# Rows of ones in the packed keys of two attentions: DMA copies replaced by memsets of VectorE and GpSimd

## The chip, the cores and the metric

The kernel is one launch on the 8 cores of one Trainium2 chip. Each core computes one of 8 parts of the work. The metric is the device time of the slowest core in microseconds (us), as the median of several executions.

## What is computed

The input is x, 4 sequences of 512 tokens with 256 channels, and a context of 1601 tokens with 128 channels. Four residual layers follow each other:

```
x = x + L0_xattn(layernorm(x), ctx)    # causal self attention + cross attention on ctx, 16 heads of 16
x = x + L0_ffn(layernorm(x))           # two local-attention blocks with window 128, GELU feed-forward
x = x + L1_xattn(layernorm(x), ctx)    # cross attention on ctx, 16 heads of 16
x = x + L1_ffn(layernorm(x))           # mixture of 8 experts, two of them per token, with capacity
```

An attention is softmax(q k^T / 4) v in each head. The change touches only how one constant operand of the first and the third layer is written.

## The kernel before, in words

The program runs phase after phase; an all-engine barrier ends each block. The phase `first` holds the causal self attention (512 keys) and the cross attention (1601 keys) of layer L0, the phase `last` holds the cross attention ("late") of L1. Each of the two has a block written by `prepare` and then a block written by `attend`.

Operands of the scores. Queries and keys are split into three bf16 parts, and the parts are laid out as rows of the packed operands `qpack` and `kpack` (128 partitions x 16 heads x tokens, bf16), so that one matmul over 112 rows (`ROWS`, L824) gives the score. Sixteen further rows (`MAX_ROW`: 96 in even heads, 48 in odd heads) carry in `qpack` the negated maximum of each query, in parts, and in `kpack` the number 1, so that the same matmul subtracts the maximum. These ones are what the change is about. `pair_row` says where a part goes: in an even head rows 0 to 95, in an odd head 64 to 111 for the first three parts (LEAD) and 0 to 47 for the others (REST). The parts reach `kpack` and `qpack` through DRAM: they are spilled (L260) and brought back by the DMAs of `pack` (L197).

`prepare`, in order of what depends on what: VectorE takes the statistics of the layer norm (L149, L152); GpSimd turns them into `rstd` (L305, L307); VectorE then writes the normalized activations `xn` with four TENSOR_SCALAR instructions (`normalize`, L298), one per 128 tokens. TensorE needs all four (`xn_done`) and the weights, transposes xn (L498), ScalarE evicts the transposes (L472), and TensorE makes queries and keys (L511). Each 512 (or 401) columns of them are a unit: ScalarE writes its first part (L228), VectorE the remainder (L237), ScalarE the second part (L247), GpSimd the third (L255), SyncE spills all three (L260). In `first` the values of the self attention (L315) and transposes of the context (L493) lie between the units. At the end SyncE waits for the spills (L423 or L427), and the block's barrier comes. Each engine works through its own queue in the order in which the program is written.

On GpSimd, directly behind `rstd`, stands `setup["pool"]`: it memsets 32 rows of head 0 of each `kpack` to 1.0 in bf16 (L927), then zeroes `wo` (L929) and `bv` (L931) and writes the ones column of the values (L934, L984). On SyncE `setup["ones"]` waits for L927 and issues, for each attention, two DMAs that copy these ones from SBUF to SBUF: into the seven other even heads (L922) and into the eight odd heads (L923). In `attend`, TensorE waits for `ones_in` once, before the first score matmul (L818).

Of the kernel before, what the change touches and what calls it, by code (L numbers as in the profile page):

```python
# [22 lines left out]
F32 = mybir.dt.float32  # L23
# [9 lines left out]
H, D = 16, 16  # L33
# [10 lines left out]
MAX_ROW = (96, 48)  # L44
# [4 lines left out]
RING_BANKS = [0, 2]  # L49
MAXES = 4  # L50
EARLY_LOOKS = 12
OWN_BANKS = [0, 1, 2, 3]
LAG = 2
PROBS = 10
# [238 lines left out]
def normalize(nc, dve, pool_done, src, xn, stats, mv, rstd, ln_done, xn_done):  # L293

    layernorm_stats(nc, dve, src, stats, mv, ln_done, 0)
    dve.wait_ge(pool_done, 1)
    for t in range(NT):
        nc.vector.tensor_scalar(xn[:, t], src(t), mv[:, t, 0:1], rstd[:, t:t + 1], ALU.subtract, ALU.mult) \  # L298
          .then_inc(xn_done, 1)
# [29 lines left out]
def prepare(nc, k, ph, ps, x_b, a, attentions, cross, ctxT, setup):  # L329
# [5 lines left out]
    with Phase(nc, f"{ph.name}_prep") as own:  # L335
# [5 lines left out]
        weights, loads = {}, []  # L341
# [53 lines left out]
        with nc.Block() as block:  # L395
            @block.sync
            def _(sp):
                with nc.allow_non_contiguous_dma(reason="bias columns"):
                    for name, dst, src in loads:
                        sp.dma_start(dst[:], src).then_inc(weights_in[name], 16)  # L400
                    if cross is not None:
                        full = (context.KT - 1) * P
                        sp.dma_start(ctx_tok[:, 0:context.KT - 1, :], a["ctx_512"][0, 0:full, :]
                                     .rearrange("(k p) c -> p k c", p=P)).then_inc(ctx_in, 16)
                        sp.dma_start(ctx_tok[0:TC - full, context.KT - 1, :], a["ctx_512"][0, full:TC, :]) \
                          .then_inc(ctx_in, 16)
                        setup["context_loads"](sp)
                keys_stored = [it for it, _, _ in attentions if it.keys_stored]
                for it in keys_stored:
                    pack(sp, it, "k", 0, LEAD)  # L410

                setup["ones"](sp)
                last_unit = {}
                for job in in_order:
                    last_unit[by_name[job[1]], job[0], job[2]] = unit_of[job]
                tasks = list(last_unit)
                now = [task for task in tasks if task[0] is attentions[0][0] and task[2] == 0]
                at_once = max(last_unit[task] for task in now)
                for u in range(len(units)):
                    split.spill(sp, u)  # L420
                    if u == min(at_once + 2, len(units) - 1):
                        for v in range(max(0, at_once - split.ring + 1), at_once + 1):
                            sp.wait_ge(*split.spilled_by(v))  # L423
                        for it, kind, c in now:
                            pack(sp, it, kind, c, LEAD)
                for u in range(max(0, len(units) - split.ring), len(units)):
                    sp.wait_ge(*split.spilled_by(u))  # L427
                first = now + [(it, "k", 0) for it in keys_stored]
                then = [task for task in [(it, "k", 1) for it in keys_stored] + tasks if task not in now]
                setup["packs"] = [(*task, REST) for task in first] + [(*task, rows) for c in range(len(then)) for task in [then[c]]  # L430
                                                                      for rows in (LEAD, REST)]
# [10 lines left out]
            @block.vector  # L442
            def _(dve):
                normalize(nc, dve, rstd_done, lambda t: x_b[:, t, :], xn, stats, mv, rstd, ln_done, xn_done)
                for job, who in order:
                    if who != "dve":
                        continue
                    dve.wait_ge(*jobs.made_at(job))
                    split.remainder(dve, unit_of[job], jobs.bank(job)).then_inc(jobs.taken["dve"], 1)
# [66 lines left out]
def attend(nc, k, ph, ps, attentions, x_b, wo, bo, setup, ctxT=None, beside=()):  # L516
# [82 lines left out]
    with nc.Block() as block:  # L599
# [189 lines left out]
        def _(pe):  # L789
# [19 lines left out]
            def score(s, m):  # L809
                n, kt = steps[s]  # L810
                it, g = groups[n]
                i = HG * s + m
                at, rows = it.ktiles[kt]
                q0 = first_query(n, kt)
                if s == 0 and m == 0:
                    pe.wait_ge(setup["ones_in"], 32 * len(attentions))
                if kt == 0 and m == 0:
                    for kind in "qk":  # L818
                        pe.wait_ge(it.packed[kind, g // 2, REST], PACKED[REST])
                    pe.wait_ge(m_in[n % 2], 16 * HG * (n // 2 + 1))  # L820
                if i >= S2_RING:
                    pe.wait_ge(exp_done, i - S2_RING + 1)
                out = ps[0:rows, SCORE_BANK + i % S2_RING, :]
                ins = nc.tensor.matmul(out[:, q0:T], it.kpack[0:ROWS, g * HG + m, at:at + rows],  # L824
                                       it.qpack[0:ROWS, g * HG + m, q0:T], start=True, stop=not it.causal)
                if it.causal:
                    ins = nc.tensor.matmul(out[:, q0:q0 + P], k["identb"][:], k["q_from_k"][:], start=False, stop=True)  # L827
                ins.then_inc(s2_mm, 1)
# [70 lines left out]

def projection_setup(nc, ph, attentions, wo, bo, wo_src, bo_src, bv_srcs):  # L900

    zeroed, one_head, wo_in, bo_in, ones_in, bv_in = (
        ph.sem(s) for s in ("zeroed", "one_head", "wo_in", "bo_in", "ones_in", "bv_in"))
    bv = [ph.sb(f"bv{n}", [P, NG]) for n in range(len(bv_srcs))]

    def loads(sp):
# [7 lines left out]
                for j, rows in enumerate([src.rearrange("(g j d) -> j d g", j=HG, d=D)[j] for j in range(HG)]):  # L914
                    sp.dma_start(dst[32 * j:32 * j + D, :], rows).then_inc(bv_in, 16)

    def ones(sp):
        for n, it in enumerate(attentions):
            sp.wait_ge(one_head, n + 1)
            even, odd = MAX_ROW  # L920
            ones = it.kpack[even:even + D, 0:1, 0:it.nk]
            sp.dma_start(it.kpack[even:even + D, 2:H:2, 0:it.nk], ones.to_broadcast([D, H // 2 - 1, it.nk])).then_inc(ones_in, 16)  # L922
            sp.dma_start(it.kpack[odd:odd + D, 1:H:2, 0:it.nk], ones.to_broadcast([D, H // 2, it.nk])).then_inc(ones_in, 16)  # L923

    def pool(pool):
        for it in attentions:
            nc.gpsimd.memset(it.kpack[MAX_ROW[0]:MAX_ROW[0] + 32, 0, :], 1.0).then_inc(one_head, 1)  # L927
        pool.wait_ge(one_head, len(attentions))
        nc.gpsimd.memset(wo[:], 0.0).then_inc(zeroed, 1)  # L929
        for dst in bv:  # L930
            nc.gpsimd.memset(dst[:], 0.0).then_inc(zeroed, 1)  # L931
        pool.wait_ge(zeroed, 1 + len(bv))
        for it in attentions:
            nc.gpsimd.memset(it.vals[:, :, :, D:D + 1], 1.0)  # L934

    def pool_later(pool):
        pool.wait_ge(bv_in, 16 * HG * len(bv))
        if len(bv) > 1:
            nc.gpsimd.tensor_tensor(bv[0][:], bv[0][:], bv[1][:], ALU.add)

    return {"loads": loads, "ones": ones, "pool": pool, "pool_later": pool_later, "wo_in": wo_in, "bo_in": bo_in, "ones_in": ones_in,
            "bv": bv[0]}


def weights_of(layer, names):
# [1069 lines left out]
```

## Time and profile before

| | value |
|---|---|
| median of 3 runs | 1057.37 us (1057.24 to 1062.76) |
| span of the profiled execution, slowest core (core 3) | 1048.1 us |
| spans of the eight cores | 1029.6 to 1048.1 us |
| TensorE (PE) busy | 799.2 us, 76% |
| VectorE (DVE) busy | 464.8 us, 44% |
| ScalarE (ACT) busy | 448.6 us, 43% |
| GpSimd (POOL) busy | 175.6 us, 17% |
| DMA, mean | 57.79 MB, 55 GB/s |

The span goes from a core's first to its last instruction; what lies around it (1057.37 - 1048.1 = 9.3 us) is in the device time only. Engine shares are means over stages with different limits. Times of a row are microseconds from the start of the span unless they are marked ns. SPq is SyncE's queue. "PEclk" is the TensorE clock that was granted, as a share of 2.4 GHz.

### The profile page before, as it was taken

To read this page: it belongs to the slowest core of one execution; us is meant where nothing else is said; L and a number is where in the kernel's file an instruction comes from. 1 tells how busy PE (TensorE), PEld (TensorE's weight loads), DVE (VectorE), ACT (ScalarE), POOL (GpSimd) and SP (SyncE) were. 2 spreads that over 40 slices of the span, in tenths; PEclk is the share of its full clock that TensorE was granted. 3 is DMA by queue.
4 is the path that set the end of the run, shared out by engine and by line. 5 is a ranking of instruction groups with operands and counts; after the bars stand their busy time and mean duration, and the time that the engine had idled before them with its cause. 6 is when DMAs were issued, how large, how long until landed. Compare 5 with 4: busy or idle time off the path is not lost. (4 is left out here: it accounts for less than half of the span.)

```text
span 1048.1 us, 15587 instructions; the slowest of 8 cores (1029.6 to 1048.1 us)
## 1 busy us (share of the span) xinstructions
PE 799.2 (76%) x4275; PEld 382.1 (36%) x4275; DVE 464.8 (44%) x819; ACT 448.6 (43%) x892; POOL 175.6 (17%) x241
## 2 busy tenths in 40 slices
PE   5457888789998775768757867674568999886997
PEld 3213322122222342335534525453112221115897
DVE  2145667576630262633343343222887775004411
ACT  2402334467788322426237147111026776780121
POOL 3311012112121032400140240012010010112200
PEclk8756768899999985979979899877559998997899
DMA  7649202811000074000000000007950042403300
GB/s 139 152 111 139 47 27 67 103 42 40 28 14 12 1 209 148 0 6 1 3 3 1 3 3 1 5 1 127 130 80 1 4 76 105 170 12 99 83 1 11
DMA packets 65984, 57.79 MB, mean 55 GB/s; under 512 B 26513, under 2 KB 56846, under 8 KB 65902
## 3 DMA queue, kind: packets, MB, share of 16 engines
q1 hardware_dynamic: 65902, 56.80, 25.9%
q8 instruction: 39, 0.64, 0.3%
q14 instruction: 43, 0.35, 0.1%
HBM read 45.19 MB, written 8.41 MB: 51 GB/s over the span
## 5 line engine op out<-in xcount | busy, mean ns | idle before, releaser
L732 ACT ACTIVATE first_prob<-first_ps 128x512 f32<-128x512 f32 (+4 forms) x272 | 143.1, 563 | 100.6 <-PE first_ps L827 54.5
L747 DVE TENSOR_REDUCE first_mx<-first_ps 128x2 f32<-128x802 f32 (+5 forms) x160 | 147.4, 953 | 81.4 <-PE first_ps L801 48.9
L747 DVE TENSOR_REDUCE last_mx<-last_ps 128x2 f32<-128x802 f32 (+1 forms) x128 | 119.3, 984 | 45.5 <-PE last_ps L801 45.5
L732 ACT ACTIVATE last_prob<-last_ps 128x512 f32<-128x512 f32 (+1 forms) x208 | 115.9, 599 | 54.6 <-PE last_ps L824 54.4
L824 PE MATMUL last_ps<-last_late_qpack,last_late_kpack 112*128 112x512 bf16 (+1 forms) x208 | 76.1, 407 | 10.1 <-ACT last_prob L732 7.6
L824 PE MATMUL first_ps<-first_cross_qpack,first_cross_kpack 112*128 112x512 bf16 (+1 forms) x208 | 74.2, 392 | 6.3 <-ACT first_prob L732 5.7
L1628 PE MATMUL local_ps<-local_hnT,local_w 128*128 128x256 f32 (+1 forms) x192 | 54.5, 439 | 26.7 <-ACT local_gel L1384 25.7
L801 PE MATMUL last_ps<-last_late_kpack,last_late_qpack 48*128 48x401 bf16 (+1 forms) x256 | 53.2, 410 | 24.9 <-DVE last_mx L747 21.9
L801 PE MATMUL first_ps<-first_cross_kpack,first_cross_qpack 48*128 48x401 bf16 (+1 forms) x256 | 47.7, 378 | 22.6 <-DVE first_beside_rest L237 9.8
L839 PE MATMUL last_ps<-last_prob,all_late_vals 128*17 128x512 f32 (+1 forms) x416 | 57.3, 624 | 0.8 <-ACT last_sums L719 0.6
L1610 PE MATMUL local_ps<-local_wqkv,local_hT 128*128 128x512 f32 x96 | 48.1, 637 | 12.2 <-DVE local_by_cos L1458 6.9
L839 PE MATMUL first_ps<-first_prob,first_cross_vals 128*17 128x512 f32 (+1 forms) x416 | 55.3, 604 | 1.9 <-ACT first_sums L719 1.7
L1628 PEld LDWEIGHTS local_ps<-local_hnT,local_w 128*128 128x128 f32 (+1 forms) x192 | 37.3, 204 | 39.6 <-issue 34.0
L1557 PE MATMUL local_ps<-local_kz,local_qT 128*128 128x512 f32 (+1 forms) x64 | 38.1, 684 | 14.9 <-PEq L90 14.9
L824 PEld LDWEIGHTS last_ps<-last_late_qpack,last_late_kpack 112*128 112x128 bf16 (+1 forms) x208 | 17.8, 99 | 83.4 <-issue 81.0
L824 PEld LDWEIGHTS first_ps<-first_cross_qpack,first_cross_kpack 112*128 112x128 bf16 (+1 forms) x208 | 18.0, 98 | 76.0 <-issue 72.8
L1495 DVE SCALAR_TENSOR_TENSOR local_hid<-local_ps,local_b,local_gel 128x256 f32<-128x256 f32 (+1 forms) x24 | 11.6, 482 | 75.4 <-ACT local_gel L1384 58.7
L1340 ACT ACT_TABLE_LOAD x16 | 20.5, 1283 | 47.3 <-DVE local_nmx L1406 47.3
L1406 DVE TENSOR_REDUCE local_nmx<-local_ps 128x2 f32<-128x512 f32 (+1 forms) x32 | 19.8, 618 | 47.2 <-PE local_ps L1559 47.2
L801 PEld LDWEIGHTS last_ps<-last_late_kpack,last_late_qpack 48*128 48x128 bf16 x256 | 14.4, 96 | 67.0 <-issue 67.0
L1340 ACT ACTIVATE local_prob<-local_ps,local_nmx 128x256 f32<-128x256 f32 (+1 forms) x64 | 28.0, 444 | 21.7 <-DVE local_nmx L1406 18.5
L801 PEld LDWEIGHTS first_ps<-first_cross_kpack,first_cross_qpack 48*128 48x128 bf16 x256 | 13.5, 95 | 59.1 <-issue 58.7
(294 smaller groups left out, 1195.6 us busy)
## 6 DMA issues: line engine op xcount, KB each, us to landing
tail_w<-in_L_ffn_W SPq DMA_DIRECT2D x8, 1024.0 KB, 8.7
first_cross_kpack<-cross_kspill SPq DMA_DIRECT2D x24, 200.1 KB, 10.6
last_late_kpack<-late_kspill SPq DMA_DIRECT2D x24, 200.1 KB, 11.0
moe_w<-in_L_ffn_W SPq DMA_DIRECT2D x8, 512.0 KB, 7.6
local_wqkv<-in_L_ffn_wqkv SPq DMA_DIRECT2D x2, 1536.0 KB, 7.3
local_w<-in_L_ffn_w SPq DMA_DIRECT2D x2, 1364.0 KB
late_kspill<-first_beside_parts SPq DMA_DIRECT2D x6, 300.8 KB, 3.3
first_rden<-first_den_spill SPq DMA_DIRECT2D x28, 64.0 KB, 2.0
```

The lines of the kernel that those rows point to most:

```text
L732: nc.scalar.activation(prob[0:rows, i % PROBS, q0:T], ps[0:rows, SCORE_BANK + i % S2_RING, q0:T], ACT.Exp, scale=SCALE).then_inc(exp_done, 1)
L747: nc.vector.tensor_reduce(mx[:, n % MAXES, two:two + NT + 1:NT, ch], jobs.two_banks(job)[:, :, 0:it.score_columns(qt, ch)[1]], AX_X, ALU.m ...
L801: ins = nc.tensor.matmul(jobs.two_banks(job)[:, odd, 0:cols], it.qpack[rows, h, qt * P:(qt + 1) * P], it.kpack[rows, h, at:at + cols], sta ...
L824: ins = nc.tensor.matmul(out[:, q0:T], it.kpack[0:ROWS, g * HG + m, at:at + rows], it.qpack[0:ROWS, g * HG + m, q0:T], start=True, stop=no ...
L839: ins = nc.tensor.matmul(ps[32 * j:32 * j + D + 1, AV_BANK, q0:T], it.vals[0:rows, kt, g * HG + j, :], prob[0:rows, (HG * s + j) % PROBS, ...
L1340: ins = nc.scalar.activation(prob[:, u % P_RING, m, c0:2 * P], ps[:, u % S_RING, m * 2 * P + c0:(m + 1) * 2 * P], ACT.Exp, bias=nmx[:, u, ...
L1406: nc.vector.tensor_reduce(nmx[:, u], ps[:, u % S_RING, :].rearrange("p (m c) -> p m c", c=2 * P)[:, :, c0:2 * P], AX_X, ALU.max, negate=Tr ...
L1495: ins = nc.vector.scalar_tensor_tensor(out=hid[0:rows, t, :], in0=bank[0:rows, 0:HTOK], scalar=b1[0:rows, layer(prev), 0, t:t + 1], in1=ge ...
L1557: nc.tensor.matmul(out, qT[:, n, w * P:(w + 1) * P], kz[:, 2 * n:2 * n + 2, (w - 1) * P + c0:(w + 1) * P], start=True, stop=False)
L1610: ins = nc.tensor.matmul(bank, hT[:, c, t * P:(t + 1) * P], wqkv[:, layer(ahead), c, part * INNER:(part + 1) * INNER], start=(c == 0), sto ...
L1628: ins = nc.tensor.matmul(bank[0:rows, 0:HTOK], w1[:, layer(prev), c, col:col + rows], hnT[:, c, :], start=(c == 0), stop=(c == CT - 1))
```

## The change

The 32 rows around the ones (rows 96 to 127 of even heads, rows 32 to 63 of odd heads) are written by memsets, for all eight even or odd heads in one instruction per attention, on the tile seen as 32-bit words: each word holds two bf16 ones (0x3F803F80). VectorE does the even heads, in its queue behind the four instructions that write `xn`; GpSimd does the odd heads, in the place of the memsets of head 0, ahead of those of `wo`, `bv` and the values. The padded length is covered too: 512 columns are 256 words, 1602 columns are 801 words. The DMA copies and the semaphore `ones_in` go. Rows 32 to 47 of odd heads are packed over later (REST), so SyncE waits for GpSimd's memsets at the end of the block, before these packs are issued. TensorE waits for both kinds where it waited for `ones_in`.

```diff
--- before.py
+++ after.py
@@ -49,6 +49,7 @@
 RING_BANKS = [0, 2]
 MAXES = 4
 EARLY_LOOKS = 12
+ONE_TWICE = float(np.array([0x3F803F80], np.uint32).view(np.float32)[0])
 OWN_BANKS = [0, 1, 2, 3]
 LAG = 2
 PROBS = 10
@@ -409,7 +410,6 @@
                 for it in keys_stored:
                     pack(sp, it, "k", 0, LEAD)
 
-                setup["ones"](sp)
                 last_unit = {}
                 for job in in_order:
                     last_unit[by_name[job[1]], job[0], job[2]] = unit_of[job]
@@ -425,6 +425,7 @@
                             pack(sp, it, kind, c, LEAD)
                 for u in range(max(0, len(units) - split.ring), len(units)):
                     sp.wait_ge(*split.spilled_by(u))
+                setup["odd_ones_ready"](sp)
                 first = now + [(it, "k", 0) for it in keys_stored]
                 then = [task for task in [(it, "k", 1) for it in keys_stored] + tasks if task not in now]
                 setup["packs"] = [(*task, REST) for task in first] + [(*task, rows) for c in range(len(then)) for task in [then[c]]
@@ -442,6 +443,7 @@
             @block.vector
             def _(dve):
                 normalize(nc, dve, rstd_done, lambda t: x_b[:, t, :], xn, stats, mv, rstd, ln_done, xn_done)
+                setup["dve"](dve)
                 for job, who in order:
                     if who != "dve":
                         continue
@@ -813,7 +815,8 @@
                 at, rows = it.ktiles[kt]
                 q0 = first_query(n, kt)
                 if s == 0 and m == 0:
-                    pe.wait_ge(setup["ones_in"], 32 * len(attentions))
+                    pe.wait_ge(*setup["even_ones"])
+                    pe.wait_ge(*setup["odd_ones"])
                 if kt == 0 and m == 0:
                     for kind in "qk":
                         pe.wait_ge(it.packed[kind, g // 2, REST], PACKED[REST])
@@ -899,8 +902,8 @@
 
 def projection_setup(nc, ph, attentions, wo, bo, wo_src, bo_src, bv_srcs):
 
-    zeroed, one_head, wo_in, bo_in, ones_in, bv_in = (
-        ph.sem(s) for s in ("zeroed", "one_head", "wo_in", "bo_in", "ones_in", "bv_in"))
+    zeroed, wo_in, bo_in, bv_in = (ph.sem(s) for s in ("zeroed", "wo_in", "bo_in", "bv_in"))
+    even_ones, odd_ones = ph.sem("even_ones"), ph.sem("odd_ones")
     bv = [ph.sb(f"bv{n}", [P, NG]) for n in range(len(bv_srcs))]
 
     def loads(sp):
@@ -914,18 +917,22 @@
                 for j, rows in enumerate([src.rearrange("(g j d) -> j d g", j=HG, d=D)[j] for j in range(HG)]):
                     sp.dma_start(dst[32 * j:32 * j + D, :], rows).then_inc(bv_in, 16)
 
-    def ones(sp):
-        for n, it in enumerate(attentions):
-            sp.wait_ge(one_head, n + 1)
-            even, odd = MAX_ROW
-            ones = it.kpack[even:even + D, 0:1, 0:it.nk]
-            sp.dma_start(it.kpack[even:even + D, 2:H:2, 0:it.nk], ones.to_broadcast([D, H // 2 - 1, it.nk])).then_inc(ones_in, 16)
-            sp.dma_start(it.kpack[odd:odd + D, 1:H:2, 0:it.nk], ones.to_broadcast([D, H // 2, it.nk])).then_inc(ones_in, 16)
+    def ones_of(it, odd):
+
+        top = 32 * (MAX_ROW[odd] // 32)
+        return it.kpack[top:top + 32, odd:H:2, :].bitcast(F32)
+
+    def odd_ones_ready(sp):
+        sp.wait_ge(odd_ones, len(attentions))
+
+    def dve(dve):
+        for it in attentions:
+            nc.vector.memset(ones_of(it, 0), ONE_TWICE).then_inc(even_ones, 1)
 
     def pool(pool):
         for it in attentions:
-            nc.gpsimd.memset(it.kpack[MAX_ROW[0]:MAX_ROW[0] + 32, 0, :], 1.0).then_inc(one_head, 1)
-        pool.wait_ge(one_head, len(attentions))
+            nc.gpsimd.memset(ones_of(it, 1), ONE_TWICE).then_inc(odd_ones, 1)
+        pool.wait_ge(odd_ones, len(attentions))
         nc.gpsimd.memset(wo[:], 0.0).then_inc(zeroed, 1)
         for dst in bv:
             nc.gpsimd.memset(dst[:], 0.0).then_inc(zeroed, 1)
@@ -938,8 +945,8 @@
         if len(bv) > 1:
             nc.gpsimd.tensor_tensor(bv[0][:], bv[0][:], bv[1][:], ALU.add)
 
-    return {"loads": loads, "ones": ones, "pool": pool, "pool_later": pool_later, "wo_in": wo_in, "bo_in": bo_in, "ones_in": ones_in,
-            "bv": bv[0]}
+    return {"loads": loads, "odd_ones_ready": odd_ones_ready, "dve": dve, "pool": pool, "pool_later": pool_later, "wo_in": wo_in,
+            "bo_in": bo_in, "even_ones": (even_ones, len(attentions)), "odd_ones": (odd_ones, len(attentions)), "bv": bv[0]}
 
 
 def weights_of(layer, names):
```

## Rows read from the trace of the kernel before

**Rows 1.** Cores: span and mean granted clock of a core.

```profile
core 3: 1048.1 us, clock 0.852
```

**Rows 2.** Timeline, first preparation, VectorE: start, duration, engine, line, what, [idle before].

```profile
9.36 0.68 DVE L298 TENSOR_SCALAR first_prep_xn<-all_x_all,first_prep_mv,first_prep_rstd 128x256 f32<-128x256 f32 x1 [1.74 <-POOL first_prep_rstd L307]
...
9.96 1.60 DVE L298 TENSOR_SCALAR first_prep_xn<-all_x_all,first_prep_mv,first_prep_rstd 128x256 f32<-128x256 f32 x1
...
11.48 1.15 DVE L298 TENSOR_SCALAR first_prep_xn<-all_x_all,first_prep_mv,first_prep_rstd 128x256 f32<-128x256 f32 x1
...
12.55 0.39 DVE L298 TENSOR_SCALAR first_prep_xn<-all_x_all,first_prep_mv,first_prep_rstd 128x256 f32<-128x256 f32 x1
```

**Rows 3.** Timeline, first preparation, GpSimd beside rows 2.

```profile
9.37 0.52 POOL L927 MEMSET first_self_kpack<- 32x512 bf16 x1
9.83 1.58 POOL L927 MEMSET first_cross_kpack<- 32x1602 bf16 x1
11.53 0.96 POOL L929 MEMSET first_wo<- 128x1024 f32 x1
...
12.90 0.56 POOL L934 MEMSET first_cross_vals<- 128x208 f32 x1
```

**Rows 4.** Timeline, last preparation, VectorE and GpSimd.

```profile
712.84 1.59 DVE L298 TENSOR_SCALAR last_prep_xn<-all_x_all,last_prep_mv,last_prep_rstd 128x256 f32<-128x256 f32 x1 [1.70 <-POOL last_prep_rstd L307]
712.85 1.43 POOL L927 MEMSET last_late_kpack<- 32x1602 bf16 x1
...
714.35 1.19 DVE L298 TENSOR_SCALAR last_prep_xn<-all_x_all,last_prep_mv,last_prep_rstd 128x256 f32<-128x256 f32 x1
714.39 0.96 POOL L929 MEMSET last_wo<- 128x1024 f32 x1
...
716.04 0.40 DVE L298 TENSOR_SCALAR last_prep_xn<-all_x_all,last_prep_mv,last_prep_rstd 128x256 f32<-128x256 f32 x1
```

**Rows 5.** Groups by line and form: line engine op out<-in count | busy us, mean ns | idle before.

```profile
L1130 DVE TENSOR_SCALAR local_z<-all_x_all,local_mv,local_rstd 128x256 f32<-128x256 f32 x4 | 1.4, 408 | 0.6 <-POOL local_rstd L1110 0.6
L1132 DVE MEMSET local_kz<- 128x1536 f32 x1 | 1.3, 1338 | 0.3 <-issue 0.3
...
L1127 DVE MEMSET local_kz<- 128x1024 f32 x1 | 0.9, 912 | 0.2 <-issue 0.2
```

**Rows 6.** Timeline, TensorE behind xn; in the last preparation, and in the first.

```profile
716.59 1.91 PE L498 MATMUL last_ps<-all_ident,last_prep_xn 128*128 128x128 f32 x8 [2.60 <-DVE last_prep_xn L298]
...
13.67 1.94 PE L498 MATMUL first_ps<-all_ident,first_prep_xn 128*128 128x128 f32 x8 [2.85 <-DMA first_prep_cross_bq<-in_L_xattn_bcq]
```

**Rows 7.** Timeline, first preparation: what follows, TensorE on queries and keys.

```profile
31.88 2.93 PE L511 MATMUL first_ps<-first_ctxT,first_cross_kv_wk 128*128 128x401 f32 x8 [1.12 <-ACT first_ctxT L472]
```

**Rows 8.** Waits of SyncE's queue, 0 to 60 us: us in total, times, longest.

```profile
SPq L259 <- POOL first_prep_first_parts L255: 16.3, 4, 7.2
SPq L427 <- DMA cross_kspill<-first_prep_first_parts: 7.2, 3, 3.1
```

**Rows 9.** The first VectorE and GpSimd work on units, both preparations.

```profile
21.69 0.75 DVE L237 SCALAR_TENSOR_TENSOR first_prep_first_rest<-first_ps,first_prep_self_bq,first_prep_first_parts 128x512 f32<-128x512 f32 x1 [8.74 <-ACT first_prep_first_parts L228]
...
23.95 1.16 POOL L255 TENSOR_TENSOR first_prep_first_parts<-first_prep_first_rest,first_prep_first_parts 128x512 bf16<-128x512 f32 x1 [10.12 <-ACT first_prep_first_parts L247]
...
724.69 0.75 DVE L237 SCALAR_TENSOR_TENSOR last_prep_first_rest<-last_ps,last_prep_late_bq,last_prep_first_parts 128x512 f32<-128x512 f32 x1 [8.25 <-ACT last_prep_first_parts L228]
```

**Rows 10.** Windows: length, busy PE, PEld, DVE, ACT, POOL, then PEclk, DMA share, GB/s.

```profile
30.00:32.00 2.00, 0.88 (x9) 0.72 (x8) 0.00 (x0) 1.73 (x5) 0.00 (x0) 1.00 0.20 78
...
726.00:728.00 2.00, 0.00 (x0) 0.00 (x0) 0.75 (x1) 1.45 (x3) 1.04 (x1) 1.00 0.43 43
```

**Rows 11.** Waits of TensorE on core 1, 9 to 20 us.

```profile
PE first_ps L498 <- DMA first_prep_cross_bq<-in_L_xattn_bcq: 4.4, 1, 4.4
```

**Rows 12.** Vector reductions from PSUM: one of 256 and one of 1024 elements.

```profile
59.44 0.43 DVE L747 TENSOR_REDUCE first_mx<-first_ps 128x2 f32<-128x256 f32 x1 [17.97 <-PE first_ps L805]
...
66.06 1.23 DVE L747 TENSOR_REDUCE first_mx<-first_ps 128x2 f32<-128x1024 f32 x1 [0.16 <-PE first_ps L805]
```

## Prediction, made before the change was built

> **What bounds the kernel now.** I first read the spans of the cores: core 3 is last with 1048.1 us, and its trace is the one read here [rows 1]. Waiting for `ones_in` costs nothing: nothing in the waits names it, and the DMA queues are nearly empty when the copies' stretch is over, so the question is what stands around the new memsets. They lie in two blocks, the preparation of `first` (5.9 to 58 us) and that of `last` (709 to 734 us). I therefore read the timelines of both, VectorE beside GpSimd, then TensorE behind them, and last the waits of SyncE.
>
> What the reader is to see is the time of the four TENSOR_SCALAR instructions that write xn. They have one shape, and in the local layers the same shape takes 408 ns [rows 5]. In `first` they take 0.68, 1.60, 1.15 and 0.39 us [rows 2]. The first ends 0.15 us after the 0.52 us memset of GpSimd that began beside it, the second at 11.56, 0.15 us after the 1.58 us memset (9.83 to 11.41), the third at 12.63, 0.14 us after the memset of `wo` (11.53 to 12.49); only the last runs undisturbed [rows 2, 3]. In `last` the first takes 1.59 us beside a memset of 1.43 us, and the second 1.19 us beside one of 0.96 us [rows 4]. So each xn instruction is stopped for as long as one memset of GpSimd runs. Then one of VectorE passes, and then the next memset: the 1.58 us of the second memset in rows 3 are the 1.43 us of the same form in rows 4 and the 0.15 us that xn still ran.
>
> TensorE hangs on the last of the four. In `last` its transposes start at 716.59, 0.15 us after xn is done (716.04 + 0.40 = 716.44), and the wait is put down to xn [rows 4, 6]. In `first` xn is done at 12.55 + 0.39 = 12.94, but the transposes start at 13.67 because they wait for a weight DMA [rows 2, 6]: xn could be 13.67 - 13.09 = 0.58 us later at no cost. Behind them TensorE has one chain: queries, keys and values, then the context's keys at 31.88 [rows 7], and SyncE waits for GpSimd's third parts for 16.3 us in all, 7.2 at once, before it can spill and pack [rows 8]. What starts late there ends late.
>
> **What goes.** The memsets of head 0 on GpSimd (0.52 + 1.58 us in `first`, 1.43 in `last`) and six SBUF-to-SBUF DMAs. The DMAs ran beside TensorE's work, and their share of the queues has fallen to 0.20 at 30 to 32 us and to 0.43 at 726 to 728 us [rows 10], while the spills that matter are issued from 35 us and from 728 us on. I cost their removal at 0 us, with 1 us as the most that it gives (some emptier queue for the first spills in `last`). SyncE's own issues of them stand in a stretch in which it next waits for GpSimd's third parts anyway [rows 8], so these are worth nothing either. The new wait of SyncE on GpSimd's memsets stands at the end of the block, some 30 us after they are done in `first`; behind it only the barrier and the packs are queued, and it costs 0.
>
> **What comes, GpSimd.** The odd heads are 8 x 256 = 2048 words for the self attention and 8 x 801 = 6408 words for each cross attention. A memset of GpSimd takes (1.43 - 0.52) / (1602 - 512) = 0.835 ns per element and 0.09 us fixed [rows 3, 4], and VectorE's take (1338 - 912) / 512 = 0.832 ns [rows 5]; that the elements are bf16 in the one and float32 in the other makes no difference, so a word costs what a bf16 element costs. So 2048 words take 0.09 + 1.71 = 1.80 us and 6408 words 0.09 + 5.35 = 5.44 us. Breaks between runs of words add nothing that counts: the 208 single words of the values' ones take 0.56 us [rows 3], which is under 3 ns for each break, and there are 8 runs. As upper bound I take 1.04 ns per element, the slope of VectorE's reductions, (1.23 - 0.43) / 768 us [rows 12]; lower bound is 0.81, the slope from `wo` to the 1602 elements, (1.43 - 0.96) / 578 [rows 4]. I take 0.835, since it is the slope of the same line.
>
> In `first` the first xn instruction now waits for 1.80 in place of 0.52 us (+1.28) and the second for 5.44 in place of 1.43 us (+4.01). xn is done 5.29 us later, at 18.23; 0.58 us of it is covered by the weights, so the transposes start 4.71 us later. In `last` the first xn instruction waits for 5.44 in place of 1.43 us, +4.01, and nothing covers it.
>
> The Trainium skill (SBUF — State Buffer, Who interferes with whom) gives the rule behind this: GpSimd and a VectorE instruction in a two-port mode share a pair of ports, and whichever issues first holds it for the whole instruction while the other blocks fully. By that rule even a hold of 5.4 us stays whole, where the longest hold that the trace shows is 1.43 us [rows 4]; the sum by the rule is the one made here, and without it the first rival below stands.
>
> GpSimd itself is in no hurry: it ended its memsets at about 13.8 us, will at about 19.1, and is first needed at 23.95 + 4.71, after an idle time of 10.12 us [rows 3, 9].
>
> **What comes, VectorE.** Its even-head memsets stand behind xn, ahead of the first remainder. In `first` they take 1.80 + 5.44 = 7.24 us, from 18.23 to 25.5, and the remainder that had run at 21.69 is due at 26.40 [rows 9]: hidden, with 0.9 us to spare. At 1.04 ns per word they take 9.0 us, to 27.2, and the first remainder is 0.8 us late; the idle times of about 1 us between the next remainders take that up. In `last` 5.44 us end at 725.9 (727.2 at 1.04 ns), and the remainder is due at 724.69 + 4.01 = 728.7 [rows 9]. If this cover were gone, by a longer memset, each us would be one on the path. The Trainium skill (VectorE: DVE Perf Modes, Zero memsets can be issued as uint32) says that a memset takes one cycle per element whatever its type, which at the 0.96 GHz of that page is 1.04 ns; the trace's MEMSET rows say 0.83, and by either the sum is the same.
>
> **The sum.** 4.71 + 4.01 = 8.7 us, so a span of 1056.8 us. The median of the runs lies 1057.37 - 1048.1 = 9.3 us above the span, so 1066.1 us.
>
> **Rivals.**
> The most important on the other side: **GpSimd doesn't hold VectorE for a whole long memset**, but lets it in at a break, such as the end of each head's 801 words (0.67 us). Each of the four xn instructions would then wait for about 0.7 us, no more than the 3.6 us that they take together now, and the time would be 1057.4, or 1056.4 with the 1 us for the DMAs. It decides where a hold is under 1.4 us. For it: no hold over 1.6 us is seen. Against it: five holds of 0.5 to 1.4 us, each as long as its memset. Chance 0.10.
> **The delay of the first preparation is absorbed.** SyncE waits for 7.2 us for the landing of the context's key spills before the block ends [rows 8]; if the queue, and not the chain, ended it, only 4.0 us of `last` are left: 1061.4 us. Against it: these spills are issued only when the third parts are made, and nothing keeps the queue busy between 30 and 32 us [rows 10]. Chance 0.11.
> **The words aren't what is counted**, so that the 32-bit view saves nothing: 4096 and 12816 elements take 3.5 and 10.8 us, xn is 12.4 and 9.4 us later, and the time is 1057.4 + 12.4 - 0.6 + 9.4 = 1078.6 us, more where VectorE's own 14 us of memsets outlast their cover. Against it are the two slopes above. Chance 0.03.
>
> **How the numbers follow.** The forecast as worked out has a chance of 0.76. Its own range: at 1.04 ns on GpSimd xn is 1.70 + 5.32 us later in `first` and 5.32 in `last`, together 11.8 with the 0.58 taken off: 1069.2. The low end is another core: core 1 waits for its weights for 4.4 us against 2.85 us [rows 6, 11], so it has some 1.6 us more cover; were the slowest core such a one, 7.1 us come: 1064.5, and 1063.5 with the 1 us for the DMAs. About 0.5% (5.3 us) is what a measurement of this kernel can tell from no change, so the absorbed case counts as the same. The range runs from the absorbed case, 1061.0, to 1069.5. Faster by over 0.5% needs more than anything here gives: 0.03. Same: 0.10 + 0.11 less that 0.03, 0.18. Slower: 0.79.
>
> **What would show it.** In the timeline of the changed kernel the second xn instruction of `first` and the first of `last` take about 5.6 us each; right behind, TensorE's transposes start at about 18.4 us in `first`, and 7.8 us after the first xn instruction in place of 3.75 in `last`. If these instructions stay under 1.6 us, the first rival holds. If they are long but the barrier at 58 us doesn't move, the second does. MEMSET rows of 10 us mean the third. If VectorE goes straight from its memsets into the first remainder, its cover was too short. The prediction is wrong, too, if one of the later stages, which are about 990 us long, gives or takes more than 3 us.

## The result, and the profile after

The changed kernel takes 1067.12 us (median of 8 runs, 1060.23 to 1070.97) against 1057.3 us (8 runs) before. The ratio is 1.0085 with a 95% interval of 1.0044 to 1.0125, so it is slower by 4.7 to 13.2 us; the forecast was 1066.1 us, 8.7 us slower. That the medians agree within 1 us is in part luck, since the repeats below scatter by more (ratios of 1.0081 and 1.015).

The page of the changed kernel begins so, for its slowest core, core 2; its third line is the busy time of the engines:

```profile
span 1060.7 us, 15585 instructions; the slowest of 8 cores (1037.6 to 1060.7 us)
...
PE 809.4 (76%) x4275; PEld 385.3 (36%) x4275; DVE 486.2 (46%) x822; ACT 448.7 (42%) x892; POOL 184.8 (17%) x241
```

VectorE is busy for 21 us more than before and GpSimd for 9 us more, and neither is near a bound. So the shares don't tell what the change did; the timeline does. VectorE in the first and the last preparation on core 2 (lines are 1 to 7 higher than before, L299 is L298 of [rows 2, 4]):

```profile
9.17 1.96 DVE L299 TENSOR_SCALAR first_prep_xn<-all_x_all,first_prep_mv,first_prep_rstd 128x256 f32<-128x256 f32 x1 [1.74 <-POOL first_prep_rstd L308]
...
11.05 5.61 DVE L299 TENSOR_SCALAR first_prep_xn<-all_x_all,first_prep_mv,first_prep_rstd 128x256 f32<-128x256 f32 x1
...
18.52 1.76 DVE L930 MEMSET first_self_kpack<- 32x2048 f32 x1 [0.48 <-issue]
21.57 5.40 DVE L930 MEMSET first_cross_kpack<- 32x6408 f32 x1 [1.28 <-issue]
27.00 0.75 DVE L238 SCALAR_TENSOR_TENSOR first_prep_first_rest<-first_ps,first_prep_self_bq,first_prep_first_parts 128x512 f32<-128x512 f32 x1
...
721.88 5.60 DVE L299 TENSOR_SCALAR last_prep_xn<-all_x_all,last_prep_mv,last_prep_rstd 128x256 f32<-128x256 f32 x1 [1.70 <-POOL last_prep_rstd L308]
```

GpSimd beside it (the counterpart of [rows 3, 4]):

```profile
9.18 1.80 POOL L934 MEMSET first_self_kpack<- 32x2048 f32 x1
10.93 5.58 POOL L934 MEMSET first_cross_kpack<- 32x6408 f32 x1
16.62 0.96 POOL L936 MEMSET first_wo<- 128x1024 f32 x1
...
721.89 5.43 POOL L934 MEMSET last_late_kpack<- 32x6408 f32 x1
```

The first xn instruction ends at 11.13, 0.15 us after the memset of 1.80 us; the second ends at 16.66, 0.15 us after the next one. In `last` an instruction that computes 256 elements for each partition takes 5.60 us. TensorE waits for exactly that, now in `first` too, where it was a weight DMA that it waited for [rows 6]; its timeline on the same core:

```profile
18.19 1.94 PE L500 MATMUL first_ps<-all_ident,first_prep_xn 128*128 128x128 f32 x8 [7.12 <-DVE first_prep_xn L299]
...
729.63 1.94 PE L500 MATMUL last_ps<-all_ident,last_prep_xn 128*128 128x128 f32 x8 [8.23 <-DVE last_prep_xn L299]
733.33 5.91 PE L513 MATMUL last_ps<-last_prep_xnT,last_prep_late_wq 128*128 128x512 f32 x8 [1.76 <-ACT last_prep_xnT L474]
748.30 0.59 PE L872 MATMUL last_ps<-all_onesb,all_sum_rows 128*128 128x128 bf16 x4 [9.07 <-PEq L396]
```

And SyncE's queue in the first 70 us, of which [rows 8] is the counterpart, waits for GpSimd's third parts for 25.5 us in place of 16.3, while its wait for the landing of the spills is what it was. The 9.2 us more aren't the delay: 3.7 us of them are time in which SyncE had issued the copies before (14.18 to 17.89 us on core 3). The two rows:

```profile
SPq L260 <- POOL first_prep_first_parts L256: 25.5, 4, 16.5
SPq L427 <- DMA cross_kspill<-first_prep_first_parts: 7.5, 3, 2.8
```

The time of one run moves by several us with the granted clock of the long stages, so the stage lengths tell more. For the table I read the same marks from the timelines of all eight cores of a kernel's profile and took their mean, in us. "xn" goes from the start of the first to the end of the last of the four instructions; "to PE" from the start of the first to the first transpose; "queries" is the run of the eight query matmuls of `last`; "prep" goes from the first VectorE instruction of the block to TensorE's first matmul in the next one. The first of two numbers is for `first`, the second for `last`.

| kernel | xn | to PE | queries | prep | ratio to before |
|---|---|---|---|---|---|
| before | 3.59, 3.60 | 5.13, 3.75 | 5.52 | 52.3, 25.2 | |
| before, again | 3.59, 3.60 | 5.07, 3.75 | 5.73 | 52.4, 25.4 | |
| changed | 8.87, 7.61 | 9.02, 7.75 | 6.30 | 55.8, 29.9 | 1.0085 [1.0044, 1.0125] |
| changed, again | 8.86, 7.61 | 9.01, 7.75 | 6.43 | 56.4, 30.0 | 1.0150 [1.0114, 1.0185] |
| GpSimd's half | 8.87, 7.61 | 9.02, 7.75 | 6.50 | 55.6, 29.8 | 1.0082 [1.0043, 1.0121] |
| GpSimd's half, again | 8.87, 7.61 | 9.02, 7.75 | 6.47 | 56.8, 29.8 | 1.0106 [1.0024, 1.0189] |
| VectorE's half | 3.58, 3.60 | 4.69, 3.75 | 5.95 | 51.4, 25.4 | 1.0023 [0.9986, 1.0060] |
| GpSimd in bf16 | 15.91, 12.94 | 16.05, 13.09 | 6.05 | 64.0, 34.9 | 1.0189 [1.0131, 1.0248] |
| one memset per head | 1.65, 3.47 | 4.50, 3.62 | 5.55 | 50.7, 24.8 | 1.0015 [0.9973, 1.0056] |
| GpSimd after xn | 1.38, 1.38 | 4.60, 1.94 | 5.50 | 51.2, 22.9 | 0.9982 [0.9944, 1.0019] |
| before, GpSimd after xn | 1.38, 1.38 | 4.79, 1.53 | 3.94 | 51.6, 24.7 | 1.0013 [0.9987, 1.0039] |
| changed, more warm-up | 8.88, 7.61 | 9.02, 7.75 | 6.29 | 56.2, 29.9 | 1.0162 [1.0105, 1.0219] |
| GpSimd after xn, warm-up | 1.38, 1.38 | 4.86, 1.85 | 3.67 | 49.1, 20.9 | 0.9969 [0.9942, 0.9997] |

The two preparations of the changed kernel are 3.5 + 4.7 = 8.2 us longer than before, out of a difference of 9.8 us between the medians; the attention block of `first` and the local layers, which lie between them, are the same within 1 us on the mean core (302.9 against 302.0 and 345.2 against 345.5 us), and what lies behind the preparation of `last` is 1.7 us shorter (308.6 against 310.3 us). A third run of the change, below, has no row, because in its profile one die ran at a lower clock than the other.

### The profile page after: what moved, and what is told of

The parts are those of the page before. It is cut to its first block and busy times, and to the rows that moved or that the text cites. A ratio compares the mean times of both kernels' runs of the same rounds, so it can differ in the third digit from the quotient of the medians.

```text
span 1060.7 us, 15585 instructions; the slowest of 8 cores (1037.6 to 1060.7 us)
## 1 busy us (share of the span) xinstructions
PE 809.4 (76%) x4275; PEld 385.3 (36%) x4275; DVE 486.2 (46%) x822; ACT 448.7 (42%) x892; POOL 184.8 (17%) x241
## 5 line engine op out<-in xcount | busy, mean ns | idle before, releaser
L1617 PE MATMUL local_ps<-local_wqkv,local_hT 128*128 128x512 f32 x96 | 54.5, 711 | 10.0 <-DVE local_hT L1494 5.3
L842 PE MATMUL first_ps<-first_prob,first_cross_vals 128*17 128x512 f32 (+1 forms) x416 | 56.4, 614 | 1.9 <-ACT first_sums L721 1.7
L1564 PE MATMUL local_ps<-local_kz,local_qT 128*128 128x512 f32 (+1 forms) x64 | 42.0, 748 | 15.7 <-PEq L91 15.7
L1347 ACT ACT_TABLE_LOAD x16 | 20.5, 1283 | 47.5 <-DVE local_nmx L1413 47.5
```

The source lines that it names most:

```text
L842: ins = nc.tensor.matmul(ps[32 * j:32 * j + D + 1, AV_BANK, q0:T], it.vals[0:rows, kt, g * HG + j, :], prob[0:rows, (HG * s + j) % PROBS, ...
L1347: ins = nc.scalar.activation(prob[:, u % P_RING, m, c0:2 * P], ps[:, u % S_RING, m * 2 * P + c0:(m + 1) * 2 * P], ACT.Exp, bias=nmx[:, u, ...
L1564: nc.tensor.matmul(out, qT[:, n, w * P:(w + 1) * P], kz[:, 2 * n:2 * n + 2, (w - 1) * P + c0:(w + 1) * P], start=True, stop=False)
L1617: ins = nc.tensor.matmul(bank, hT[:, c, t * P:(t + 1) * P], wqkv[:, layer(ahead), c, part * INNER:(part + 1) * INNER], start=(c == 0), sto ...
```

## The experiments

The theory: a GpSimd memset and an xn instruction of VectorE exclude each other, each for a whole instruction of the other. The rivals: VectorE's own memsets cost the time; the missing copies do; or the hold has an upper length.

**Each half alone.** GpSimd's half keeps its memsets of the odd heads; VectorE's memsets go, and a copy takes their place:

```diff
-                setup["dve"](dve)
...
+    def even_copies(sp):
+        sp.wait_ge(odd_ones, len(attentions))
+        for it in attentions:
+            even, odd = MAX_ROW
+            ones = it.kpack[odd:odd + D, 1:2, 0:it.nk]
+            sp.dma_start(it.kpack[even:even + D, 0:H:2, 0:it.nk], ones.to_broadcast([D, H // 2, it.nk])).then_inc(even_ones, 16)
```

> GpSimd's half alone: it memsets the odd heads as in the changed kernel, the even heads are DMA copies of an odd head's rows, VectorE writes no ones. Port theory (a memset of GpSimd stops each xn instruction of VectorE for its whole length): the four xn instructions take 8.9 us in first and 7.6 us in last as with the whole change, the transposes start 9.0 and 7.75 us after the first xn instruction, and the time is that of the changed kernel, 1.006 to 1.010 of before. Rival (the time comes from VectorE's own memsets ahead of the first remainder): xn may be as long, but the preparations are as short as before, 52.3 and 25.2 us, ratio 1.000. Rival (the missing copies change when the queues are busy): ratio near 1.000 too, since copies are back.

VectorE's half is the kernel before with L922 replaced by VectorE's memset behind xn:

```diff
-            sp.dma_start(it.kpack[even:even + D, 2:H:2, 0:it.nk], ones.to_broadcast([D, H // 2 - 1, it.nk])).then_inc(ones_in, 16)
...
+            nc.vector.memset(it.kpack[top:top + 32, 2:H:2, :].bitcast(F32), ONE_TWICE).then_inc(even_ones, 1)
```

> VectorE's half alone: it memsets seven even heads behind xn, GpSimd memsets head 0 in bf16 as before, the odd heads are DMA copies as before. Port theory: xn takes 3.6 us in both preparations as before, VectorE's memsets (7 x 256 and 7 x 801 words, 7.9 us at 1.04 ns) end before the first remainder, preparations of 52.3 and 25.2 us, ratio 0.999 to 1.001. Rival (VectorE's memsets are what costs): ratio 1.006 to 1.010, the first remainder comes straight behind the memsets.

GpSimd's half has every length of the table within 0.2 us of the whole change, and its ratio of 1.0082 is that of the whole change. VectorE's half has the xn times of before and preparations of 51.4 and 25.4 us (52.3 and 25.2 before), and a ratio that can't be told from 1. Both rivals fall: neither VectorE's memsets nor the missing copies lengthen the preparations. I ran GpSimd's half again beside the changed kernel:

> GpSimd's half alone again. Port theory: the same preparations (55.7 and 29.9 us) and the same ratio as the whole change beside it, within 0.4%. Rival (VectorE's memsets add something of their own, 1.0085 or 1.015 against 1.008): the whole change is over 0.4% above this one.

> The changed kernel a third time, beside GpSimd's half on the same chip. The two results so far are 1.0085 and 1.015, the preparations give 8.2 to 8.9 us (0.8%) in both. Theory that only the preparations count: 1.006 to 1.010. Theory that the rest of the kernel takes part by a lower granted clock: over 1.010 again, with a mean clock at least 0.01 under that of before.

The whole change came out at 1.0081 [1.0041, 1.0120] and the half at 1.0106, so nothing points to a cost of VectorE's part.

**Twice the words.** GpSimd writes the same bytes as bf16 elements:

```diff
-            nc.gpsimd.memset(ones_of(it, 1), ONE_TWICE).then_inc(odd_ones, 1)
+            nc.gpsimd.memset(ones_of(it, 1).bitcast(BF16), 1.0).then_inc(odd_ones, 1)
```

> The changed kernel with GpSimd's memsets on bf16 elements in place of 32-bit words: 4096 and 12816 elements (3.5 and 10.8 us at 0.835 ns) in place of 2048 and 6408. Port theory, twice the dose: xn takes 8.87 + 1.71 + 5.35 = 15.9 us in first and 7.61 + 5.35 = 13.0 us in last, the preparations grow by as much, to about 63 and 35 us, ratio about 1.020 to 1.026. If a memset is counted by bytes or the hold has an upper length, xn stays at 8.9 and 7.6 us.

GpSimd on the slowest core (core 3), and the four xn instructions of each block in the view by line (min/median/max in ns):

```profile
9.86 3.50 POOL L934 MEMSET first_self_kpack<- 32x4096 bf16 x1
13.31 10.91 POOL L934 MEMSET first_cross_kpack<- 32x12816 bf16 x1
```

```profile
L299 DVE TENSOR_SCALAR first_prep_xn<-all_x_all,first_prep_mv,first_prep_rstd x4: 395/2402/10941, 9.9 to 25.4; 128x256 f32<-128x256 f32 x4
L299 DVE TENSOR_SCALAR last_prep_xn<-all_x_all,last_prep_mv,last_prep_rstd x4: 394/924/10932, 730.1 to 742.6; 128x256 f32<-128x256 f32 x4
```

xn takes 15.91 and 12.94 us, forecast to 0.1 us. The hold is whole at 0.5, 1.4, 1.8, 5.4 and 10.8 us: there is no upper length up to here. The preparations are 8.2 and 5.0 us longer than in the changed kernel, where xn is 7.0 and 5.3 us longer, and the ratio is 1.0189, just under the range of 1.020 to 1.026 that was expected. So 8.2 us more in the preparations came with 0.8%, and 21.4 us more with 1.9%.

**The same words in eight instructions.**

```diff
-            nc.gpsimd.memset(ones_of(it, 1), ONE_TWICE).then_inc(odd_ones, 1)
-        pool.wait_ge(odd_ones, len(attentions))
+            for j in range(H // 2):
+                nc.gpsimd.memset(ones_of(it, 1)[:, j:j + 1, :], ONE_TWICE).then_inc(odd_ones, 1)
+        pool.wait_ge(odd_ones, H // 2 * len(attentions))
```

> The changed kernel with GpSimd's memset cut into eight, one per odd head (256 words or 801 words each). Port theory with the hold lasting one instruction: each xn instruction waits for one short memset only, 0.30 + 0.15 us in first and 0.76 + 0.15 us in last, so the four take about 1.8 us and 3.6 us, the transposes wait for the weights again in first and start 3.8 us after the first xn instruction in last; preparations of 52.3 and 25.2 us, ratio 1.000. Rival (GpSimd holds the ports as long as it has memsets queued, or what counts is the number of words): 8.9 and 7.6 us stay, ratio 1.006 to 1.010.

The view by line of this kernel:

```profile
L299 DVE TENSOR_SCALAR first_prep_xn<-all_x_all,first_prep_mv,first_prep_rstd x4: 466/474/475, 9.0 to 10.2; 128x256 f32<-128x256 f32 x4
L299 DVE TENSOR_SCALAR last_prep_xn<-all_x_all,last_prep_mv,last_prep_rstd x4: 922/928/929, 714.7 to 717.2; 128x256 f32<-128x256 f32 x4
```

All four are alike now: each waits for one memset of 256 words in `first` and of 801 words in `last`. GpSimd has the same words to write, and the 5.3 and 4.0 us that xn had lost are gone, in `first` with 1.9 us more (8.87 to 1.65 us, and 7.61 to 3.47 in `last`). So it is neither the bytes nor GpSimd being busy, but the length of the single instruction that the waiting one meets. The ratio, 1.0015, is no longer different from 1.

**GpSimd waits for xn.**

```diff
                 pool.wait_ge(rstd_done, 1)
+                pool.wait_ge(xn_done, NT)
                 setup["pool"](pool)
```

> The changed kernel, but GpSimd waits for the four xn instructions before its first memset. Port theory: each xn instruction takes 0.40 us, four take 1.6 us, in both preparations; in first the transposes wait for the weights (5.1 us after the first xn instruction, as before), in last they start 1.75 us after it, 2.0 us earlier than before; GpSimd is done some 9 us after xn, before its first third part; preparations of 52.3 and 23.2 us, ratio 0.997 to 0.999. Rival (VectorE's memsets and GpSimd's, now side by side, hold each other up): VectorE's take over 7 us for 6408 words, the first remainder is late, and the ratio stays above 1.003.

```profile
L299 DVE TENSOR_SCALAR first_prep_xn<-all_x_all,first_prep_mv,first_prep_rstd x4: 407/408/414, 10.2 to 11.2; 128x256 f32<-128x256 f32 x4
L299 DVE TENSOR_SCALAR last_prep_xn<-all_x_all,last_prep_mv,last_prep_rstd x4: 405/406/413, 714.5 to 715.5; 128x256 f32<-128x256 f32 x4
```

The four take the 408 ns of their form elsewhere [rows 5]. `last` is 2.3 us shorter than before, and VectorE's and GpSimd's memsets, which now run side by side, take what they took apart: on the slowest core (core 7) GpSimd's take 1.80 and 5.43 us and VectorE's 1.76 and 5.40 us in their rows. The ratio of 0.9982 can't be told from 1, and 2.3 us couldn't be expected to be.

**Is the wait alone what helps?** The same line in the kernel before, copies and all:

> The kernel before, with DMA copies and all, but GpSimd waits for the four xn instructions before its memsets of 1602 bf16. Port theory: xn takes 1.4 us in place of 3.6 in both; the gain is only in last, where nothing else is late: transposes 1.9 us after the first xn instruction, preparation 23.4 us (25.2 before), first stays at 51 to 52; ratio 0.998, the same as the changed kernel with that wait, since the copies are hidden. Rival (the memsets in place of copies give something of their own): this kernel stays 1 us or more in preparation time behind the changed one with the wait (51.2 and 22.9 us).

xn is as short here, the transposes start earlier still (1.53 us), the queries run at full clock on seven of the eight cores (3.67 us; 3.94 on the mean core), and yet `last` takes 24.7 us, 1.8 us more than with memsets. Those 1.8 us are too few, because in the kernel with memsets only one core had full clock in its queries. Cores that are alike in both (first transpose at 1.53 us, queries of 3.67 us) need 24.6 us on the mean of the seven with copies and 20.5 us on the one with memsets, 4.1 us less; with queries of 5.83 us it is 25.5 us on one core against 22.7 us on four. The waits of SyncE's queue on core 4, first of this kernel, then of the changed one with the wait:

```profile
SPq L423 <- DMA late_qspill<-last_prep_first_parts: 6.5, 1, 6.5
...
SPq L920 <- POOL last_late_kpack L928: 0.9, 1, 0.9
```

```profile
SPq L423 <- DMA late_qspill<-last_prep_first_parts: 0.9, 1, 0.9
```

The windows of core 4 in the kernel with the copies (their position and length, busy PE, PEld, DVE, ACT, POOL, PEclk, DMA share, GB/s):

```profile
716.00:718.00 2.00, 0.35 (x4) 0.11 (x2) 0.00 (x0) 1.99 (x3) 1.76 (x4) 1.00 1.04 125
718.00:720.00 2.00, 1.48 (x4) 0.79 (x5) 0.00 (x0) 0.38 (x1) 0.38 (x1) 1.00 1.04 131
...
726.00:728.00 2.00, 0.00 (x0) 0.00 (x0) 0.00 (x0) 0.00 (x0) 0.00 (x0) 0.50 1.02 114
```

And of core 4 in the last kernel of the table, which has memsets in place of the copies and whose packs are issued 1.2 us earlier (710.05 against 711.26 us):

```profile
718.00:720.00 2.00, 2.00 (x6) 0.81 (x5) 2.00 (x1) 0.65 (x1) 1.88 (x2) 1.00 1.06 132
720.00:722.00 2.00, 0.97 (x3) 0.14 (x1) 1.59 (x3) 0.97 (x3) 1.05 (x3) 1.00 0.20 27
722.00:724.00 2.00, 0.00 (x0) 0.00 (x0) 0.61 (x1) 0.91 (x2) 1.58 (x2) 1.00 0.00 0
```

Without the copies the queues are empty from about 720.4 us on; with them they are full, and the query spills, issued at 724.9, wait behind them for 6.5 us. On the other seven cores this wait is 2.7 to 6.0 us, with memsets 0.9 to 1.3. So the copies are free only as long as xn is late; once it isn't, writing the ones with memsets gains 1.8 us as the two kernels stand, and 2.9 to 4.1 us on cores whose queries ran at the same clock. The rival in the expectation holds.

**The clock.** The table shows one thing that the delay of xn doesn't cover: the queries of `last` take 0.8 us more in the changed kernel. The windows of core 3 of the changed kernel show half the clock up to the last of them:

```profile
730.00:732.00 2.00, 0.43 (x1) 0.47 (x2) 2.00 (x1) 1.41 (x3) 0.00 (x0) 0.50 0.00 0
732.00:734.00 2.00, 2.00 (x3) 0.71 (x3) 2.00 (x1) 0.00 (x0) 0.00 (x0) 0.50 0.00 0
734.00:736.00 2.00, 2.00 (x4) 0.71 (x3) 0.51 (x1) 0.58 (x1) 0.00 (x0) 0.50 0.00 0
736.00:738.00 2.00, 2.00 (x4) 0.64 (x2) 0.75 (x1) 0.10 (x1) 0.00 (x0) 0.56 0.00 0
```

I raised the warm-up matmuls of `prepare` from 12 to 29 and 28:

> The changed kernel with 29 (first) and 28 (last) warm-up matmuls in place of 12, so that TensorE is busy until xn is done. Clock theory (in the changed kernel TensorE stands idle for 7 us, and the granted clock is at half through its transposes and for longer in the queries): transposes at full clock, queries of last take 5.5 us or less in place of 6.3, preparations of about 54 and 28.5 us, while xn stays at 8.9 and 7.6 us. Rival (the extra 0.8 us in the queries of last has nothing to do with the idle time): 6.3 us and 29.9 us stay.

Nothing moved. The 56 matmuls of the warm-up in `last` took only 8.0 us on core 5, TensorE still stood idle for 3.13 us before the transposes, and the clock had fallen to half by then; this run doesn't decide. Nor does idle time alone explain the 0.8 us: in the bf16 kernel TensorE stands idle for 11.9 to 13.6 us before the transposes of `last`, and yet on four of its cores the queries take 5.4 to 5.6 us, about as long as before the change. What sets the 0.8 us stays open. That the half clock itself comes from idle times is what the next run tests, with GpSimd behind xn, 19 and 13 warm-ups, and 8 more between transposes and queries:

```diff
+                    if job == ("xT", CT - 1):
+                        stay_warm(nc, ps[:, 7], k, 8)
```

> The changed kernel with GpSimd waiting for xn, 19 and 13 warm-up matmuls ahead of the transposes and 8 more between transposes and queries, where TensorE waits 3.7 us for ScalarE. If the half clock of TensorE through the queries comes from its idle times, the queries of last take 3.5 us in place of 5.5 and the preparations 49 and 21 us, 4 us less than with the wait alone: ratio 0.993 to 0.996. If not, 51.2 and 22.9 us and a ratio of 0.998.

Its TensorE timeline in `last` on core 3:

```profile
709.46 1.07 PE L502 MATMUL last_ps<-all_ident,last_prep_xn 128*128 128x128 f32 x8 [0.97 <-DMA last_prep_late_bq<-in_L_xattn_bq]
710.36 1.95 PE L206 MATMUL last_ps<-all_ident 128*128 128x128 f32 x16
712.70 3.67 PE L515 MATMUL last_ps<-last_prep_xnT,last_prep_late_wq 128*128 128x512 f32 x8 [0.39 <-ACT last_prep_xnT L476]
```

In `last` the clock stays full through transposes and queries, which take 3.67 us on all eight cores, in place of 5.50 on the mean core, and both preparations are 2.1 us shorter than with the wait alone. The idle time before the transposes was 0.15 to 2.21 us, and 0.39 us before the queries. In all the preparations are 7.5 us shorter than before. With a ratio of 0.9969 [0.9942, 0.9997] this version is the only one whose interval lies below 1, by 0.0003 and as one of eleven in the table, so that it beats the kernel before is barely shown; that it beats the changed kernel, at 1.015 beside it, is clear. The time follows the stages only in part (3.3 us of 7.5); the slowest of eight cores is set by the long stages too.

**Spread.** Two more runs tell what a result is worth:

> The changed kernel once more, on the chip of the next three. Port theory: preparations of 55.8 and 29.9 us, some 8 us over before, and a ratio of 1.006 to 1.010. If the first result was drift of the rest of the kernel, the ratio falls to 1.000 to 1.004 with the same preparations.

> The kernel before, profiled once more: preparations of 52.3 and 25.2 us within 0.7 us, which tells what the stage lengths of one profile are worth. xn 3.6 us in both.

Of the changed kernel's three results two are 1.008 and one is 1.015, with preparations of 56.4 and 30.0 us in the profile of the latter. The kernel with more warm-up gave 1.0162 beside the same runs of the kernel before. In the runs of 1.015 the granted clock was 0.8435 on the mean core against 0.8643 for the kernel before beside it; in the third result 0.8397 against 0.8462. In the profile of the 1.015 result the local layers take 349.6 us on the mean core, against 345.5 and 345.2 in the first profiles of before and after. The kernel before shows the same by itself: in its second profile they take 353.9 us, with preparations of 52.4 and 25.4 us. So some us come and go with the clock of the long stages; whether the change also shifts that clock, beyond its 8.2 us, stays open.

## Why the prediction was right, and where its steps missed

**The bound.** Rows 2 to 4 had each xn instruction but the last stopped for one memset of GpSimd, and what follows from that held in every profile of the changed kernel: xn 5.28 and 4.01 us later, forecast 5.29 and 4.01. "No hold over 1.6 us is seen" was the weak point; 5.4 us are held, and 10.8. Of the rule in the Trainium skill (SBUF — State Buffer, Who interferes with whom), that the first to issue has the shared pair of ports for its whole instruction, each of these bears out the second part, that the hold lasts a whole instruction. The first part isn't seen in the rows: on all eight cores the row of the first xn instruction starts about 0.01 us before that of the memset (9.17 against 9.18, 721.88 against 721.89), and it is VectorE that waits. By the same section an instruction of VectorE with at most one SBUF input and outside the two-port modes doesn't contend; VectorE's memsets behave so in the run with both side by side (1.76 and 5.40 us in the rows in both cases).

**The weights' cover.** 0.58 us was that of core 3. On the mean core it was 5.13 - 3.59 - 0.15 = 1.39 us, so the transposes of `first` are 3.89 us later, not 4.71, and the block 3.5 us. The text had named this as the low end; it should have taken the mean core, since any of them can be the last.

**`last`.** 4.01 us were forecast for the block; it is 4.65 longer. The queries' 0.8 us more weren't in the sum, and their cause is open. The two misses nearly cancel, by luck: 8.2 us against 8.7.

**VectorE's memsets.** They were taken at 0.832 ns per word from their rows, to end with 0.9 us to spare. That was the wrong end of the range. From the end of one row to the end of the next, the memset of 6408 words takes 26.97 - 20.28 = 6.69 us, or 1.04 ns per word; the row itself shows 5.40 us, and 1.28 us of "issue" stand before it. The first remainder came straight behind it at 27.00, the sign that the text had named for a cover that is too short. In GpSimd's half it started 17.14 us after the first xn instruction on core 4 (26.50 - 9.36), here 17.83 us (27.00 - 9.17): 0.7 us late, and 0.5 us against most other cores of that kernel, where the bound at 1.04 ns had said 0.8. The idle times behind it take that up, since the preparations are as long in both. The 1.04 ns agree with the Trainium skill (VectorE: DVE Perf Modes, Zero memsets can be issued as uint32): one cycle per element, which is 1.04 ns at the 0.96 GHz of that page.

**What goes.** The copies at 0 us was right for this change. The reason given, that the queues are free again before the spills are issued, holds only because xn is late, which the text didn't say. Behind an xn that isn't late the copies cost 1.8 us as run, and 2.9 to 4.1 us at equal clock.

**The rivals.** None took place. The delay of `first` wasn't absorbed (3.5 of 3.9 us came through), and the element count is what is paid.

## What to carry to other kernels

Look at the duration of short instructions that have the same shape elsewhere in the trace: one that takes 1.6 us in place of 0.4 is waiting inside its row, and the row of the other engine that ends with it names the cause. Before a long GpSimd instruction goes beside VectorE's SBUF-to-SBUF work on the critical path, put it behind that work with a semaphore, or cut it into pieces; work that is moved off the DMA queues gains only if nothing in its new place is waited for. And take a cover that differs from core to core from all the cores.

## What the runs showed that I had not expected

A MEMSET row of VectorE shows only the last four fifths of its time: 5.40 us in the row of 6.69 us for 6408 words, and the rest stands as "issue" idle time before it (1.28 us for 6408 words, 0.48 for 2048, 0.27 for the 1536 of [rows 5]). That it is the rows' starts that are late, and not their ends, is inferred: the first remainder starts at 27.00, right behind the end at 26.97.

TensorE's clock hung on little. Two cores of one kernel, the changed one with GpSimd behind xn, first core 2, then core 0:

```profile
699.41 1.07 PE L501 MATMUL last_ps<-all_ident,last_prep_xn 128*128 128x128 f32 x8 [0.38 <-DVE last_prep_xn L299]
702.65 3.67 PE L514 MATMUL last_ps<-last_prep_xnT,last_prep_late_wq 128*128 128x512 f32 x8 [2.17 <-ACT last_prep_xnT L475]
```

```profile
709.97 1.24 PE L501 MATMUL last_ps<-all_ident,last_prep_xn 128*128 128x128 f32 x8 [2.00 <-DVE last_prep_xn L299]
713.21 5.83 PE L514 MATMUL last_ps<-last_prep_xnT,last_prep_late_wq 128*128 128x512 f32 x8 [2.01 <-ACT last_prep_xnT L475]
```

With 0.38 us of idle time before the transposes the clock stayed full through 2.17 us of idle time and the queries; with 2.00 us it fell during the transposes. The kernel before with GpSimd behind xn shows the same: seven cores with 0.38 to 0.56 us kept it, the one with 2.01 us lost it. But the idle time alone doesn't decide, for in the last kernel of the table, with 26 matmuls before it in place of 24 and 16 more behind the transposes, core 5 stood idle for 2.21 us before the transposes and kept the full clock. The matmuls added before the transposes and before the queries were worth 2.1 us in each preparation; which of the two it was, no run tells apart.
